# Second cross attention: two half steps as one mirrored period, weighing two half steps late, three buffers of probabilities

## The edit

A period is now two half steps. The first goes masks, keys, pair of maxima; then both weighings of the period before stand together; the second goes pair of maxima, keys, masks, so its masks stand beside those of the next period. The third buffer holds the probabilities that wait longer. The rows of a batch are turned at half step 4 instead of 3, and the four quarters of the next batch's keys at half steps 2 and 4 of units 1 and 2, instead of 2 to 5 of unit 1.

```diff
-        pexp = w_f.rearrange("p (a n) -> p a n", a=2)
+        pexp = w[:, 0:3 * H, :].rearrange("p a n -> p (a n)").rearrange("p (a n) -> p a n", a=3)
...
-        KEYS = {(1, 2): 0, (1, 3): 1, (1, 4): 2, (1, 5): 3}
+        KEYS = {(1, 2): 0, (1, 4): 1, (2, 2): 2, (2, 4): 3}
+        ROWS_AT = 4
...
-                if b >= 1 and g == 0 and t == 3:
+                if b >= 1 and g == 0 and t == ROWS_AT:
                     turns.append(("rows", b - 1))
...
                     act.wait_ge(*at("st_ps", N + 1))
-                    if N >= 2:
-                        act.wait_ge(*at("pv", N - 1))
-                    act.activation(pexp[:, t % 2, :], PS[:, 2 * (t % 2):2 * (t % 2) + 2, :]
+                    if N >= 3:
+                        act.wait_ge(*at("pv", N - 2))
+                    act.activation(pexp[:, N % 3, :], PS[:, 2 * (t % 2):2 * (t % 2) + 2, :]
...
+            def add_masks(U, t, first):
...
+                        ins = mm(banks[half][64 * c:64 * c + 64, :].rearrange("p (a j q) -> p a j q", a=2, j=2),
+                                 identb[r, r], bc(part.unsqueeze(2), [64, 2, 2, S]), first, not first)
+                if not first:
+                    ins.then_inc(mark("st_ps"), 1)
+
+            def key_scores(U, t, first):
+
                 if t == 0:
                     pe.wait_ge(*at("qp2", U + 1))
+                banks = score_banks(U, t)
                 for a in range(2):
                     kt = 2 * t + a
                     for half, r in enumerate(halves):
                         ins = mm(banks[half][:, a * 2 * S:(a + 1) * 2 * S],
-                                 kp[r, g, kt * P:(kt + 1) * P], qp2[r, U % 2, :], False, a == 1)
-                ins.then_inc(mark("st_ps"), 1)
-                for V, n in beside:
-                    scores_for_max(V, n)
-
-            def weigh(U, t):
-
+                                 kp[r, U % G, kt * P:(kt + 1) * P], qp2[r, U % 2, :], first and a == 0,
+                                 not first and a == 1)
+                if not first:
+                    ins.then_inc(mark("st_ps"), 1)
...
-                for t in range(KT // 2):
-                    pairs = pairs_at(U, t)
-                    scores(U, t, pairs[:1])
-                    if t >= 1:
-                        weigh(U, t - 1)
-                    elif U >= 1:
-                        weigh(U - 1, KT // 2 - 1)
-                    for V, n in pairs[1:]:
+                for t in range(0, KT // 2, 2):
+                    N = U * (KT // 2) + t
+                    add_masks(U, t, True)
+                    key_scores(U, t, False)
+                    for V, n in pairs_at(U, t):
                         scores_for_max(V, n)
                     if U + 1 < B * G and t == turn_at(U):
                         turn_shift(U + 1)
-                    if b >= 1 and g == 0 and t == 3:
+                    if b >= 1 and g == 0 and t == ROWS_AT:
                         rows_turned(b - 1)
                     if b + 1 < B and (g, t) in KEYS:
                         turn_keys(b + 1, KEYS[g, t])
+                    if N >= 2:
+                        weigh(N - 2)
+                        weigh(N - 1)
+                    for V, n in pairs_at(U, t + 1):
+                        scores_for_max(V, n)
+                    key_scores(U, t + 1, True)
+                    add_masks(U, t + 1, False)
```

More of the change, by code:

```diff
@@ L2111, in scores_for_max, with score_banks @@
                 ins.then_inc(mark("smx_ps"), 1)
-            def scores(U, t, beside):
-                b, g = divmod(U, G)
+            halves = [slice(64 * half, 64 * half + 64) for half in range(2)]
+            def score_banks(U, t):
                 N = U * (KT // 2) + t
-                if t == 0 and U % (2 * G) == 0:
-                    pe.wait_ge(*at("maskS%d" % (b // 2), 32))
                 if N >= 2:
                     pe.wait_ge(*at("pexp", N - 1))
-                halves = [slice(64 * half, 64 * half + 64) for half in range(2)]
-                banks = [PS[:, 2 * (t % 2) + half, :] for half in range(2)]
+                return [PS[:, 2 * (t % 2) + half, :] for half in range(2)]
+            def add_masks(U, t, first):
+                b = U // G
+                if U % (2 * G) == 0 and t == 0:
+                    pe.wait_ge(*at("maskS%d" % (b // 2), 32))
+                banks = score_banks(U, t)
                 m0 = b * KT + 2 * t
@@ L2128, in scores @@
                         part = maskS[b // 2][r, m1:m1 + 2, :] if side else maskT[r, m0:m0 + 2, :]
-                        mm(banks[half][64 * c:64 * c + 64, :].rearrange("p (a j q) -> p a j q", a=2, j=2),
-                           identb[r, r], bc(part.unsqueeze(2), [64, 2, 2, S]), True, False)
+                        ins = mm(banks[half][64 * c:64 * c + 64, :].rearrange("p (a j q) -> p a j q", a=2, j=2),
[3 more added lines that the diff above has]
+            def key_scores(U, t, first):
                 if t == 0:
                     pe.wait_ge(*at("qp2", U + 1))
+                banks = score_banks(U, t)
                 for a in range(2):
@@ L2136, in scores, with weigh @@
                         ins = mm(banks[half][:, a * 2 * S:(a + 1) * 2 * S],
-                                 kp[r, g, kt * P:(kt + 1) * P], qp2[r, U % 2, :], False, a == 1)
-                ins.then_inc(mark("st_ps"), 1)
-                for V, n in beside:
-                    scores_for_max(V, n)
-            def weigh(U, t):
+                                 kp[r, U % G, kt * P:(kt + 1) * P], qp2[r, U % 2, :], first and a == 0,
+                                 not first and a == 1)
+                if not first:
+                    ins.then_inc(mark("st_ps"), 1)
+            def weigh(N):
+                U, t = divmod(N, KT // 2)
                 b, g = divmod(U, G)
@@ L2148, in weigh @@
                         pe.wait_ge(*at("o_t", b))
-                pe.wait_ge(*at("pexp", U * (KT // 2) + t + 1))
+                pe.wait_ge(*at("pexp", N + 1))
                 for a in range(2):
@@ L2153, in weigh @@
                                  vaug[:, g, 2 * t + a, j * VC:(j + 1) * VC],
-                                 pexp[:, t % 2, (j // 2 * HG + a * 2 + j % 2) * S:][:, 0:S],
+                                 pexp[:, N % 3, (j // 2 * HG + a * 2 + j % 2) * S:][:, 0:S],
                                  g == 0 and t == 0 and a == 0, t == KT // 2 - 1 and a == 1)
@@ L2204, in _ @@
                 unit(U)
-            weigh(B * G - 1, KT // 2 - 1)
+            weigh(B * G * (KT // 2) - 2)
+            weigh(B * G * (KT // 2) - 1)
             rows_turned(B - 1)
```

## The program it belongs to

```python
def _L1_xattn_ref(value, key, query, mask, W_fc, b_fc):
    ...
    v = value.reshape(N, Sv, HEADS, HEAD_DIM)
    k = key.reshape(N, Sk, HEADS, HEAD_DIM)
    q = query.reshape(N, Sq, HEADS, HEAD_DIM)
    energy = jnp.einsum('nqhd,nkhd->nhqk', q, k)
    energy = jnp.where(mask == 0, jnp.float32(-1e+20), energy)
    attention = jax.nn.softmax(energy / jnp.sqrt(jnp.float32(E)), axis=3)
    out = jnp.einsum('nhql,nlhd->nqhd', attention, v).reshape(N, Sq, E)
    out = out @ W_fc.T + b_fc
...
x = x + _L1_xattn_ref(ctx_1024, ctx_1024, _layernorm(x, axis=-1), mask_Bx1xSxS2_ik1, L1_xattn_W_fc, L1_xattn_b_fc)
```

## The kernel as it stood

| what | us |
| --- | --- |
| median of 3 runs | 705.87 (705.59 to 706.07) |
| the profiled execution, its own time | 705.88 |
| its span in the trace | 704.2 |
| TensorE busy | 650.7 (92%) |
| VectorE, ScalarE, GpSimd busy | 491.1, 396.5, 126.9 |
| 440 to 460 us (inside the stage): TensorE, VectorE, ScalarE busy, of 20.00 | 20.00, 17.74, 12.81 |
| DMA into the key blocks, issue to landing, median | 4.3 (from the high part), 4.5 (from the low part) |

### Its profile

How to read it: one execution, slowest core, us unless ns; L and a number is a source line. 1 busy time by engine, 2 the same in 40 slices (tenths; PEclk the granted TensorE clock), 3 DMA queues, 4 the chain that set the end, 5 groups by cost and what they waited for, 6 DMA issues and landing times.

```text
span 704.2 us, 20217 instructions
## 1 busy us (share of the span) xinstructions
PE 650.7 (92%) x7752; PEld 446.2 (63%) x7752; DVE 491.1 (70%) x1370; ACT 396.5 (56%) x1432; POOL 126.9 (18%) x185
## 2 busy tenths in 40 slices
PE   4799999999889999879998899999999999978997
PEld 4577777777667776559984355555555555544597
DVE  5678787878865746652226889888988988156474
ACT  2888888888845421444441266666666666712261
POOL 5222422424332101300002011111111110002000
PEclk9999999999999999989999999999999999999999
DMA  6200020110513303036647006555564550120000
GB/s 188 60 25 3 15 64 0 44 35 10 177 75 42 39 1 113 8 87 142 123 67 178 2 2 92 68 146 81 65 158 64 75 107 2 36 86 1 1 2 16
DMA packets 39392, 44.03 MB, mean 63 GB/s; under 512 B 7819, under 2 KB 33302, under 8 KB 37014
## 3 DMA queue, kind: packets, MB, share of 16 engines
q1 hardware_dynamic: 39318, 43.02, 29.0%
HBM read 25.71 MB, written 0.26 MB: 37 GB/s over the span
## 4 chain that ended last, share of the span: by engine, by line
PE 63%; DVE 15%; ACT 12%; issue 7%; POOL 2%; DMA 1%; DVEq 0%; POOLq 0%; ACTq 0%; SPq 0%
PE banks L1702 57%; ACT sb_home L881 9%; PE banks L1705 6%; DVE sb_arena L1178 3%; DVE sb_xn L1117 1%; POOL sb_rstd L702 1%; DVE sb_arena L1275 1%; DVE sb_kw L1187 1%; DVE sb_stats L1104 1%; DVE sb_qss L1257 1%; DVE sb_xn L1482 1%; DMA sb_w<-in_L_xattn_w_in 1%; DVE sb_home L1233 1%; ACT sb_kw L902 1%; POOL sb_arena L495 1%
## 5 line engine op out<-in xcount | busy, mean ns | idle before, releaser
L1035 ACT ACTIVATE sb_w<-banks 128x1024 f32<-128x1024 f32 x128 | 131.1, 1024 | 81.2 <-PE banks L1702 80.8
L881 ACT ACTIVATE sb_home<-banks 128x128 f32<-128x128 f32 x512 | 134.6, 335 | 12.1 <-PE banks L1702 8.6
L881 ACT ACTIVATION_READ_ACCUMULATOR sb_home<-banks 128x1 f32 x512 | 125.4, 268 | 0.0
L1702 PE MATMUL banks<-sb_kp 128*128 128x512 f32 x392 | 104.8, 410 | 5.8 <-DVE sb_kp L1223 3.1
L1702 PE MATMUL banks<-sb_arena 128*32 128x256 f32 (+5 forms) x2192 | 98.7, 305 | 11.1 <-DVE sb_arena L1178 7.1
L1482 DVE CUSTOM_DVE_ANT_0 sb_arena<-banks,sb_home 128x512 f32<-128x512 f32 x128 | 88.4, 690 | 22.6 <-PE banks L1702 22.4
L1702 PEld LDWEIGHTS banks<-sb_arena 128*32 128x32 f32 (+2 forms) x2192 | 71.9, 115 | 41.3 <-DVE sb_arena L1178 11.2
L1482 DVE CUSTOM_DVE_ANT_0 sb_xn<-banks,sb_home 128x512 f32<-128x512 f32 x128 | 87.8, 686 | 0.0
L1702 PEld LDWEIGHTS banks<-sb_kp 128*128 128x128 f32 x392 | 70.9, 191 | 25.6 <-ACT sb_msq L884 3.9
L1702 PE MATMUL banks<-sb_w,sb_home 128*9 128x128 f32 x2048 | 80.4, 275 | 0.6 <-ACT sb_w L1035 0.6
L1178 DVE TENSOR_TENSOR sb_arena<-sb_arena,sb_kw 128x1024 f32<-128x1024 f32 x64 | 75.5, 1221 | 1.9 <-DVE sb_kw L1187 0.7
(11 more groups left out here) (344 smaller groups left out, 962.1 us busy)
## 6 DMA issues: line engine op xcount, KB each, us to landing
sb_kp<-sb_ctxT_hi SPq DMA_DIRECT2D x64, 128.0 KB, 4.3
sb_ctxT_hi<-in_ctx SPq DMA_DIRECT2D x16, 256.0 KB, 4.1
sb_arena<-in_ctx SPq DMA_DIRECT2D x16, 256.0 KB, 5.4
sb_w<-in_L_ffn_w SPq DMA_DIRECT2D x16, 256.0 KB, 4.2
sb_kp<-sb_ctxT_lo SPq DMA_DIRECT2D x32, 128.0 KB, 4.5
sb_home<-in_L_ffn_w SPq DMA_DIRECT2D x8, 512.0 KB, 5.8
sb_home<-in_mask_Bx1xSxS_ik SPq DMA_DIRECT2D x2, 1024.0 KB, 9.3
sb_ctxT_lo<-in_mask_Bx1xSxS_ik SPq DMA_DIRECT2D x1, 1024.0 KB, 5.0
```

The costliest lines, as they stand in the source:

```text
L881: act.activation(sq[:, j % 2, h * D:(h + 1) * D], PS[:, 1 + 2 * (j % 2) + h // 4, h % 4 * D:(h % 4 + 1) * D], ACT.Square, accum_out=ss[:, ...
L1035: act.activation(pexp[:, t % 2, :], PS[:, 2 * (t % 2):2 * (t % 2) + 2, :] .rearrange("p a n -> p (a n)"), ACT.Exp, scale=float(D) ** -0.5) \
L1702: return pe.matmul(dst, lhsT, rhs, start=start, stop=stop, skip_group_check=True)
```

## Measured

The kernel now needs 4.0% more time.

The changed kernel took 734.26 us (733.25 to 735.96, 4 runs) against 705.97 us for the kernel before; the ratio is 1.0403, 95% interval 1.0379 to 1.0427. It is 28.3 us slower. Single executions of some kernels took about 10 us longer at a lower granted clock, and all ratios leave these out. The profiled execution took 735.96 us with a span of 733.9 us, 29.7 us more than the span before.

The account below looks back on a forecast made before the run. TensorE was taken to set the time where the change acts. 705.9 - 15 + 3 - 2 + 28 + 4.5 = 724 us, forecast as 722 since transfers may issue faster or the turn come earlier; range 711 to 731.

Parts of the forecast that it names:

- the new place of the key turns: Start of next batch's maxima: TensorE waits about 9.3 us for key transfers in each of three batches, 28 us lost.
- The clock after each wait: TensorE after each of three key-transfer waits: slow restart at a lower granted clock, 1.5 us each, 4.5 us lost.
- The gain per change of tile shape: TensorE's tile-shape boundaries: six become four per two half steps, 0.12 us each in 64 periods, about 15 us off.
- the 3 us taken back for VectorE and the ring of banks: Half steps: VectorE gets pairs less evenly and maxima shifts take one of three banks between pairs; 3 us lost.
- The 2 us for spreading the key turns: Key turns: next batch's keys no longer turned in four half steps in a row, 2 us off.
- The strongest way to the other side: First-group transfers land within about 3 us of the turn, three stalls under 6 us together, 698 us; chance of faster 0.08.

## Review

### Why the prediction was right in its direction and wrong in its size

722 us were forecast, between 711 and 731, and 734.26 us were measured.

**The main cause of the slowdown is the new place of the key turns, and was forecast.** The last quarter of a batch's keys is turned in half step 4 of unit 2, and the next pair of maxima needs six transfers that can be issued only after it. In the changed kernel TensorE stood still three times, 29.4 us in all, of which 28 were forecast. Changing the place of the keys alone in the kernel before, one line, made it 35.7 us slower (742.31 against 706.63); moving the keys to half steps 0, 2, 4 and 6 of unit 1 in the changed kernel brought its span from 733.9 to 705.6 us. From turn to pair the changed kernel took 11.5 us, where 10.8 were forecast. In the kernel before, the same transfers had eight half steps, and TensorE never waited for them.

The 11.5 us split into 2.5 us from turn to first issue, 5.0 us of issuing six transfers one behind another, and 4.6 us from the start of the last issue to the pair, of which 0.6 are that issue and already counted. The Trainium skill, "DMA: Bandwidth & Descriptors", "Anatomy of one DMA — SWDGE (gpsimd) path", says of a DMA issued by GpSimd that its fixed cost is mostly completion latency and not setup. The transfers here are issued by SyncE, and the trace doesn't part moving the data from completion; it shows that issuing all six took longer than the landing of the last.

**The clock after each wait was priced too low.** The prediction had 1.5 us a wait, from a stretch of 4 us whose granted clock was 0.57. In the changed kernel the clock stayed at 1.2 GHz for 5.4, 6.1 and 6.4 us of work after its three waits of 9.8 to 9.9 us. Filling the waits with idle matmuls kept it at 2.4 GHz and gave 6.2 us back, 2.1 a wait, with the pair no earlier. Units 2, 6 and 10 took on average 25.7 us; a unit without keys takes 12.3 and two turns 1.3, so wait and clock together cost 12.1 us each, 36.2 in all, where 32.5 were forecast. Less the 29.4 us of waiting, 6.8 us are the clock, where 4.5 were forecast.

The Trainium skill, "TensorE: Matmul & The Clock Gate", under "HAM oscillation", describes a kernel whose every wait for a DMA throttles the clock again, so that the cost is paid once per wait. The traces here agree: 0.50 after each of the three waits.

**The gain per change of tile shape was right.** Six changes in two half steps became four, forecast at 0.24 us a period, and a plain period went from 3.13 to 2.87 us, 0.26. Over 64 periods that is 16.6 us, for a forecast of 15. The Trainium skill, "TensorEngine Tiling (Array Packing)", key properties, says that changing the tiling mode, not just the tile, drains the engine; the 0.13 us for each change that is gone agrees with that.

**The step that failed is the 3 us taken back for VectorE and the ring of banks.** It was worth 8.7 us. The shift of the maxima cost 0.80 us a unit in place of 0.37, which is 0.43 more in each of 15 units, 6.5 us. Unit 0 took 1.6 us more although it has the gain of four periods (1.0 us), so 2.6 us were lost there, 0.4 of them in its shift: that leaves 2.2. In its first period, which has no weighings yet to put between them, four pairs follow one another; TensorE waited 3.4 us for VectorE's maxima in unit 0, in four waits, where it waited 1.2 us in two in the kernel before, and the granted clock was 0.50 from 400 to 405 us (before: 0.91).

VectorE is busy 11.51 of 12.30 us in a unit without key turns, where it was 11.48 of 12.89: the same work in a shorter round. In the period with the shift it is busy 3.63 of 3.67 us and runs from one maximum to the next without a gap, so there its own work sets the time. The order of shift and weighing does not: with the shift put behind the weighings (and the keys in their old place) a unit took 12.28 instead of 12.30 us. No run took work off VectorE, so how much a lighter VectorE would give back is not shown.

**The 2 us for spreading the key turns did not come.** A turned quarter costs 0.66 to 0.68 us in the changed kernel; before, four in a row cost 2.8 to 3.1 us a unit, 0.70 to 0.78 each. Over all twelve quarters the gain is about 0.8 us.

So the forecast had 32.5 us of loss and 14 of gain, and rounded the sum of 724 down to 722. The traces, 29.7 us apart, have 36.2 us of loss and 6.5 us of gain: 16.6 from the boundaries and 0.8 from the keys, less 8.7 for VectorE and the ring, and less 2.2 ahead of the stage, which the forecast had at nothing (1.3 of them are one block of 128 matmuls at about 205 us, at a lower granted clock than in the kernel before). Of the miss, 3.7 us are the longer waits and the clock, 7.5 the smaller gain, and 2 the rounding down, for which no row stood; the medians, at 28.3 us, lie 1.4 us less apart than the traces.

**The strongest way to the other side** wanted the transfers to land within 3 us of the turn. They took 11.5 us, and issuing alone takes 5.0. The 698 us that were to follow without stalls were not reached with the keys at half steps 0, 2, 4 and 6 of unit 1 either: that kernel took 707.14 us and is level with the one before (707.78 beside it). In the mirrored order with the keys at their old half steps, 2 to 5 of unit 1, the kernel took 710.51 us: the waits for transfers were gone, but TensorE waited 11.6 us for the splitting of quarters, since ScalarE splits a quarter behind the probabilities of its half step, and in the second half of a period their scores come after the turn.

### What to carry to other kernels

When the work that produces something is moved later in an engine's order, count the whole chain up to its first consumer (here turn, two splits, six serial issues, landing: 11.5 us) against the work that stands between them on the engine that would wait, before counting what the move tidies up. A saved quarter of a microsecond per round is worth its sum only until the next engine is full: compare the shortened round with that engine's busy time, and look at the rounds that carry extra work first, and at the first round, where work that usually stands between is missing. Price a long wait on TensorE with its slow restart, here 2.1 to 2.6 us for each of three waits of 9.8 us.

### What the runs showed of the hardware that was not expected

Ahead of the stage, in work that the change does not touch, all five kernels with the mirrored period had a fall of the clock at about 205 us which the two kernels with the old order did not have. The kernel before, then the changed kernel, in the same windows:

```profile
202.00:206.00 4.00, 1.85 (x48) 1.00 0.02 4
206.00:210.00 4.00, 3.95 (x103) 1.00 0.00 0
```

```profile
202.00:206.00 4.00, 1.53 (x37) 0.91 0.02 4
206.00:210.00 4.00, 4.00 (x86) 0.66 0.00 0
```

TensorE stands idle for 2.45 us there in the one and 2.47 us in the other. The 128 matmuls behind it took 4.97 and 6.23 us, 1.3 of the 2.2 us by which the stage starts later. The length of the idle time does not tell the kernels apart: it was 2.45 and 2.46 us in the two that kept the clock, and 2.45 to 2.48 us in the five that lost it, whose 128 matmuls took 6.00 to 6.23 us. Each kernel has one trace, and the cause stays open.

The clock's way back also differed: after a wait of 9.6 us in the kernel before with only the keys moved late it was 0.50 from 448 to 453 us and still 0.70 from 453 to 458. That is about 9 us at 1.2 GHz after work came back at 447.06, and as long after the second wait, where the changed kernel had 5.4 to 6.4.
